# An AdaLN transformer block: a reordered opening, the row-of-ones fill by transfer, and split projections issued as one block

**Profile.** How to read it: one execution, slowest core, us unless ns; L and a number is a source line. 1 busy time by engine, 2 the same in 40 slices (tenths; PEclk the granted TensorE clock), 3 DMA queues, 4 the chain that set the end, 5 groups by cost and what they waited for, 6 DMA issues and landing times.

```text
span 1205.4 us, 19120 instructions
## 1 busy us (share of the span) xinstructions
PE 1148.4 (95%) x6720; PEld 529.7 (44%) x6720; DVE 854.2 (71%) x2252; ACT 769.5 (64%) x1583; POOL 196.5 (16%) x350
## 2 busy tenths in 40 slices
PE   4689999999999999999999999999999999999988
PEld 4433444533445443334454544454344443333357
DVE  4679877878778888872467667787877888876020
ACT  3455775477764768767665477547776466877841
POOL 2333221112110111101132142111211001110020
PEclk9788999999999999999989999999999999999999
DMA  6900040002200002100114104000210000000000
GB/s 220 122 10 2 3 65 1 20 17 47 22 1 9 28 1 46 22 1 1 36 24 45 52 33 66 2 18 1 50 17 2 9 11 1 2 1 1 1 18 18
DMA packets 32113, 31.52 MB, mean 26 GB/s; under 512 B 4369, under 2 KB 31249, under 8 KB 32017
## 3 DMA queue, kind: packets, MB, share of 16 engines
q1 hardware_dynamic: 30992, 29.38, 12.7%
q10 hardware_dynamic: 1024, 0.92, 0.3%
HBM read 10.10 MB, written 4.19 MB: 12 GB/s over the span
## 4 chain that ended last, share of the span: by engine, by line
PE 80%; ACT 8%; DVE 2%; issue 1%; DMA 1%; SPq 0%; POOL 0%; DVEq 0%; POOLq 0%; ACTq 0%
PE psum L1108 21%; PE psum L1123 18%; PE psum L1092 17%; PE psum L1204 9%; ACT probs L883 4%; PE psum L1074 3%; PE psum L1075 3%; PE psum L1076 3%; PE psum L1189 2%; ACT xn L891 1%; PE psum L1176 1%; PE psum L1159 1%; ACT hT L924 1%; PE psum L1180 1%; ACT o_sb L898 1%
## 5 line engine op out<-in xcount | busy, mean ns | idle before, releaser
L883 ACT ACTIVATE probs<-psum 128x512 f32<-128x512 f32 (+3 forms) x1280 | 610.0, 539 | 339.4 <-PE psum L1092 336.4
L959 DVE TENSOR_REDUCE row_max<-psum 128x1 f32<-128x512 f32 x768 | 506.5, 685 | 84.4 <-PE psum L1123 80.6
L1123 PE MATMUL psum<-k_stack,q_stack 96*128 96x512 bf16 (+3 forms) x1280 | 398.7, 354 | 6.4 <-DMA q_stack<-part 2.2
L1092 PE MATMUL psum<-q_stack,k_stack 98*128 98x512 bf16 (+3 forms) x1280 | 383.9, 352 | 8.5 <-issue 4.5
L964 DVE CUSTOM_DVE_ANT_0 scratch<-psum,causal 128x128 bf16<-128x128 f32 (+3 forms) x512 | 243.4, 485 | 89.5 <-issue 61.8
L1108 PE MATMUL psum<-probs,values 128*32 128x512 f32 (+3 forms) x2560 | 302.7, 545 | 3.0 <-POOL probs L846 1.4
L846 POOL TENSOR_SCALAR_AFFINE_SELECT probs<-probs 128x256 f32<-128x256 f32 x256 | 105.8, 416 | 792.2 <-ACT probs L883 791.1
L1123 PEld LDWEIGHTS psum<-k_stack,q_stack 96*128 96x128 bf16 x1280 | 111.9, 98 | 255.1 <-ACT probs L883 80.9
L1092 PEld LDWEIGHTS psum<-q_stack,k_stack 98*128 98x128 bf16 x1280 | 120.3, 98 | 179.5 <-ACT probs L883 48.0
L1204 PE MATMUL psum<-wdown_g,relu 128*128 128x256 f32 x512 | 130.3, 383 | 0.0
L1204 PEld LDWEIGHTS psum<-wdown_g,relu 128*128 128x128 f32 x512 | 94.7, 191 | 19.9 <-issue 1.5
(11 more groups left out here) (89 smaller groups left out, 635.9 us busy)
## 6 DMA issues: line engine op xcount, KB each, us to landing
q_stack<-part SPq DMA_DIRECT2D x96, 128.0 KB, 4.6
xs<-x SPq DMA_DIRECT2D x8, 512.0 KB, 4.1
out<-xs SPq DMA_DIRECT2D x16, 256.0 KB, 2.1
k_stack<-part SPq DMA_DIRECT2D x42, 64.0 KB, 2.8
wdown_g<-w_down SPq DMA_DIRECT2D x2, 1024.0 KB, 8.9
relu<-w_mod SPq DMA_DIRECT2D x1, 1024.0 KB, 7.7
probs<-w_up SPq DMA_DIRECT2D x1, 1024.0 KB, 10.3
relu<-w_mod ACTq DMA_DIRECT2D x1, 512.0 KB, 5.5
```

Source lines behind the costliest of these rows:

```text
L883: nc.scalar.activation(probs[:, u % PROBS, h, first:], psum[:, bank_of[step], first:], ACT.Exp, scale=SCALE).then_inc(s_exp, 1)
L959: nc.vector.tensor_reduce(to, psum[:, bank, :], AX_X, ALU.max).then_inc(s_max_free, 1)
L1092: nc.tensor.matmul(psum[:, bank_of[step], first:], k_stack[0:SHIFT_ROWS, g, slices(key_tile(c, j))], q_stack[0:SHIFT_ROWS, c % 2, GH * g + ...
L1123: nc.tensor.matmul(psum[:, bank_of[step], 0:wide], q_stack[0:ROWS, c % 2, GH * g + m, slices(i)], k_stack[0:ROWS, g, keys:keys + wide], st ...
```

**Old kernel.**

| what | value |
|---|---|
| median of 3 runs | 1206.65 us (1205.73 to 1208.43) |
| the profiled execution: its own time, and its span | 1207.16 us, 1205.4 us |
| PE busy | 1148.4 us (95%) |
| DVE busy | 854.2 us (71%) |
| ACT busy | 769.5 us (64%) |
| POOL busy | 196.5 us (16%) |
| PE busy in 0 to 15 us, 15 to 45, 45 to 80 | 5.71, 21.30, 23.22 us |
| DVE busy in the same stretches | 4.32, 13.94, 27.47 us |
| PE busy in 80 to 200 us, 200 to 400, 400 to 600 | 115.45, 198.60, 199.36 us |
| PE busy in 600 to 900 us, 900 to 1150, 1150 to 1206 | 289.68, 249.28, 45.77 us |
| granted TensorE clock in 15 to 45 us, 45 to 80 | 0.77, 0.80 of full speed |

**Task.**

```python
B, S, DIN, DIM = (1, 1024, 256, 256)
NH, NKV = (16, 4)
HD = DIM // NH
...
q = (x @ wq.T).reshape(b, s, NKV, GS, HD)
k = (x @ wk.T).reshape(b, s, NKV, HD)
v = (x @ wv.T).reshape(b, s, NKV, HD)
scale = jnp.asarray(HD ** 0.5, x.dtype)
att = jnp.einsum('bsgmd,btgd->bgmst', q, k) / scale
causal = jnp.triu(jnp.ones((s, s), bool), 1)
att = jnp.where(causal, -jnp.inf, att)
att = jax.nn.softmax(att, axis=-1)
ctx = jnp.einsum('bgmst,btgd->bsgmd', att, v).reshape(b, s, DIM)
return ctx @ wo.T
...
h = jax.nn.relu(jnp.einsum('bsh,hi->bsi', hidden_states, W1) + b1)
return jnp.einsum('bsi,ih->bsh', h, W2) + b2
...
x = L0_attn_x        # (2, 2048, 256), float32
mod = (_silu(L0_c) @ L0_wmod).reshape(L0_c.shape[0], 6, 1, -1)
sa, ca, ga, sb, cb, gb = (mod[:, 0], mod[:, 1], mod[:, 2], mod[:, 3], mod[:, 4], mod[:, 5])
ga = (2 * (ga >= 0) - 1) * jnp.maximum(jnp.abs(ga), 0.25)
gb = (2 * (gb >= 0) - 1) * jnp.maximum(jnp.abs(gb), 0.25)
h = _layernorm(x, axis=-1) * (1 + ca) + sa
x = x + ga * _L0_attn_ref(h, L0_attn_wq, L0_attn_wk, L0_attn_wv, L0_attn_wo)
h = _layernorm(x, axis=-1) * (1 + cb) + sb
x = x + gb * _L0_ffn_ref(h, L0_ffn_W1, L0_ffn_b1, L0_ffn_W2, L0_ffn_b2)
```

**Modification.** The shift rows of ones of `k_stack` are written by two DMAs from a small tile of ones, and no longer by a VectorE memset. The first chunk's key parts are stacked by SyncE's queue, as all others are, and no longer by ScalarE's. In `intro` the second chunk's layer norm stands behind the first chunk's kv and first q projection, and its normalisation and transposes behind the whole of the first chunk's projections; the second part of the modulation, the gates and the transposes come into `intro`, and `begin` has the maxima of the first round directly behind the second chunk's kv projection. A fill of q, kv or up is one step of six matmuls, no longer two steps of three; the model's costs are doubled to match. All steps behind the opening are ordered anew by `fit`.

```diff
--- before.py
+++ after.py
@@ -74,7 +74,7 @@
 
 
 SPLIT = ("q", "kv", "up")
-PIECES = {"q": DH, "kv": DH, "wo": 2, "up": DH, "down": MT}
+PIECES = {"wo": 2, "down": MT}
 GATE_STEPS = 5
 PROBS = 3
 SCALES = 6
@@ -122,7 +122,7 @@
     if step[0] == "values":
         return 4 * columns(step[1], step[3])
     if step[0] == "fill":
-        return (3 if step[1] in SPLIT else 4) * CHUNK if step[1] in PIECES else 2 * CHUNK
+        return 6 * CHUNK if step[1] in SPLIT else 4 * CHUNK if step[1] in PIECES else 2 * CHUNK
     return 0
 
 
@@ -195,7 +195,7 @@
         if what in ("xT", "hT"):
             when.append(self.get("xn", "1" if what == "xT" else "2", c))
         elif what == "kv":
-            when.append(self.get("h", "xT", c, piece))
+            when.append(self.get("h", "xT", c, DH - 1))
         elif what == "v":
             when.append(self.get("vT", c))
         elif what == "oT":
@@ -205,7 +205,7 @@
         elif what == "wo":
             when.append(self.get("ctxT", c, DH - 1))
         elif what == "up" and n == 0:
-            when.append(self.get("h", "hT", c, piece))
+            when.append(self.get("h", "hT", c, DH - 1))
         elif what == "down" and n == 0 and piece < MT // 2:
             when.append(self.get("relu", c, 2 * piece + 1))
         return max(when)
@@ -281,7 +281,7 @@
         elif kind == "fill":
             _, what, c, n, piece = step
             if what in SPLIT:
-                cost = 690
+                cost = 1380
             else:
                 cost = 866 if what in PIECES else 470
             done = self.on_pe(cost, ready)
@@ -350,7 +350,7 @@
 
     def project(c):
         steps = fill("kv", c, 1) + fill("q", c, 1) + [("middle", "kv", c, 0)]
-        return steps + fill("q", c, DH)[DH:] + [("middle", "q", c, 0)] + fill("v", c, 1) + [("middle", "q", c, 1)]
+        return steps + fill("q", c, DH)[1:] + [("middle", "q", c, 0)] + fill("v", c, 1) + [("middle", "q", c, 1)]
 
     def stats(kind, c):
         return [(kind, c, i) for i in range(CT)]
@@ -437,16 +437,16 @@
             middle.insert(spot, ("scale", b, n))
 
     intro = [("load", 0), ("load_raw", "qkv"), ("load_mod",), ("load", 1), ("load_raw", "up"), ("load", 2),
-             ("load", 3), ("load_back", 0)]
+             ("load", 3), ("ones",), ("load_back", 0)]
     intro += stats("ln1", 0) + [("split", "qkv")] + stats("xn1", 0) + fill("mod", 0, 1)
-    intro += fill("xT", 0, DH) + [("ones",)] + stats("ln1", 1) + stats("xn1", 1)
-    intro += fill("kv", 0, 1) + fill("q", 0, 1) + [("middle", "kv", 0, 0), ("middle", "q", 0, 0)]
-    intro += fill("q", 0, DH)[DH:] + fill("v", 0, 1) + [("middle", "q", 0, 1), ("split", "up")]
-
-    begin = fill("mod", 0, 2)[1:] + fill("gate", 0, B) + fill("xT", 1, DH) + [("gates",)]
-    begin += fill("kv", 1, 1) + fill("q", 1, 1)
-    begin += maxima(0, 0) + [("negmax", 0, 0), ("maxrows", 0, 0), ("middle", "kv", 1, 0)]
-    begin += [("middle", "q", 1, 0)] + fill("q", 1, DH)[DH:] + fill("v", 1, 1) + [("middle", "q", 1, 1)]
+    intro += fill("xT", 0, DH) + fill("kv", 0, 1) + fill("q", 0, 1) + stats("ln1", 1)
+    intro += [("middle", "kv", 0, 0), ("middle", "q", 0, 0)] + fill("q", 0, DH)[1:] + fill("v", 0, 1)
+    intro += [("middle", "q", 0, 1)] + stats("xn1", 1) + fill("xT", 1, DH)
+    intro += fill("mod", 0, 2)[1:] + fill("gate", 0, B) + [("gates",), ("split", "up")]
+
+    begin = fill("kv", 1, 1) + maxima(0, 0) + [("negmax", 0, 0), ("maxrows", 0, 0)] + fill("q", 1, 1)
+    begin += [("middle", "kv", 1, 0), ("middle", "q", 1, 0)] + fill("q", 1, DH)[1:] + fill("v", 1, 1)
+    begin += [("middle", "q", 1, 1)]
 
     kept = fill("down", last - 1, CT // 2)[MT:]
     steps = [("fill", "oT", *rounds[-1], 0)] + kept[:2] + fill("ctxT", last, DH) + kept[2:3] + fill("wo", last, CT // 2)
@@ -564,6 +564,7 @@
         ident = sb("ident", [P, P])
         ident_b = sb("ident_b", [P, P], BF16)
         causal = sb("causal", [P, CHUNK])
+        ones = sb("ones", [GROUPS * SLOTS * CT, P], BF16)
         mhalf = sb("mhalf", [P, CT])
         mone = sb("mone", [P, DH, B])
 
@@ -626,6 +627,7 @@
         s_o = sem("o_copied")
 
         s_const = sem("constants_ready")
+        s_row = sem("row_of_ones_ready")
         s_ones = sem("shift_rows_of_keys_ready")
         s_cleared = sem("constants_cleared")
         s_cexp = sem("cond_exp_ready")
@@ -729,10 +731,15 @@
                         sp.dma_start(raw, src.rearrange("(k p) n -> p k n", p=P)).then_inc(s_raw[step[1]], DMA)
                     if step[1] == "up":
                         sp.dma_start(bup[:], b_up).then_inc(s_raw["up"], DMA)
+                elif kind == "ones":
+                    sp.wait_ge(s_row, 1)
+                    for r in range(ROWS, SHIFT_ROWS):
+                        sp.dma_start(k_stack[r:r + 1, :, :].rearrange("a g (t n) -> a (g t) n", n=P), ones[:])\
+                            .then_inc(s_ones, DMA)
                 elif kind == "load_mod":
                     sp.dma_start(wmod[:, :, 2 * D:], w_mod.rearrange("(k p) n -> p k n", p=P)[:, :, 2 * D:])\
                         .then_inc(s_wmod[1], DMA)
-                elif (splits(step) or kind == "middle") and step[1:3] != ("kv", 0):
+                elif splits(step) or kind == "middle":
 
                     what, c = step[1:3]
                     n = column(step)
@@ -771,6 +778,7 @@
             nc.gpsimd.memset(causal[:], 0.0).then_inc(s_cleared, 1)
             nc.gpsimd.memset(mhalf[:], -0.5).then_inc(s_const, 1)
             nc.gpsimd.memset(mone[:], -1.0).then_inc(s_const, 1)
+            nc.gpsimd.memset(ones[:], 1.0).then_inc(s_row, 1)
             pool.wait_ge(s_cleared, 3)
             for m in (ident, ident_b):
                 nc.gpsimd.affine_select(out=m[:], in_=m[:], compare_op=ALU.not_equal, fill=1.0, base=0,
@@ -864,13 +872,6 @@
                 bank = bank_of[step]
                 nc.scalar.activation(part[0][:, n, :], psum[:, bank, :], ACT.Copy).then_inc(s_hi, 1)
 
-            def stack_first_keys(p, written):
-
-                act.wait_ge(written, 1)
-                for r in (r for r, q in enumerate(K_PARTS) if q == p):
-                    act.dma_start(k_stack[slices(r, HD), :, slices(0, CHUNK)],
-                                  part[p][P // 2:P, DH, :]).then_inc(s_stack[DH], DMA)
-
             for step in plan:
                 kind = step[0]
                 if kind == "scores":
@@ -906,10 +907,6 @@
                     wait_drained(act, *step[1:])
                     n = column(step)
                     nc.scalar.activation(part[1][:, n, :], rest[:, n, :], ACT.Copy).then_inc(s_mid, 1)
-                    if step == ("middle", "kv", 0, 0):
-                        stack_first_keys(1, s_mid)
-                    elif step == ("middle", "q", 0, 0):
-                        stack_first_keys(2, s_lo)
                 if not ends(step):
                     continue
                 _, what, c, n, _ = step
@@ -931,8 +928,6 @@
                     wait_filled(act, step)
                     nc.scalar.activation(vT[:], psum[0:P // 2, bank, :], ACT.Copy).then_inc(s_vT, 1)
                     split_high(step, DH)
-                    if c == 0:
-                        stack_first_keys(0, s_hi)
                 elif what == "ctxT":
                     wait_filled(act, step)
                     nc.scalar.activation(ctxT[:, n, :], src, ACT.Copy).then_inc(done, 1)
@@ -946,8 +941,6 @@
 
         @block.vector
         def _(dve):
-            pair_of_ones = float(np.array([0x3F803F80], np.uint32).view(np.float32)[0])
-
             for step in plan:
                 kind = step[0]
                 if kind == "max":
@@ -998,8 +991,6 @@
                         dve.wait_ge(s_ln, lns.at(step, -1))
                         nc.vector.tensor_scalar(neg_mean[:], mv[:, :, 0], -1.0, None, ALU.mult).then_inc(s_ln, 1)
                         nc.vector.tensor_scalar(var_eps[:], mv[:, :, 1], EPS, None, ALU.add).then_inc(s_var, 1)
-                elif kind == "ones":
-                    nc.vector.memset(k_stack[ROWS:SHIFT_ROWS, :, :].bitcast(F32), pair_of_ones).then_inc(s_ones, 1)
                 elif step == ("split", "qkv"):
                     for n, (parts, raw, _) in enumerate(split_weights("qkv")):
 
@@ -1085,7 +1076,7 @@
 
                         pe.wait_ge(s_negrow, negrows.at(("maxrows", c, g)))
                         if (c, g) == (0, 0):
-                            pe.wait_ge(s_ones, 1)
+                            pe.wait_ge(s_ones, 2 * DMA)
                     if h == 0 and unit_no[(c, g, j)] >= PROBS:
 
                         assert place[("values", *units[unit_no[(c, g, j)] - PROBS])] < place[step]
@@ -1158,13 +1149,14 @@
                     for i in range(CT):
                         last = nc.tensor.transpose(to[:, slices(i)], xn[:, i, slices(n)], ident[:])
                 elif what in ("q", "kv"):
-                    if what == "kv":
-                        pe.wait_ge(s_h, hs.at(fill_end("xT", c, piece)))
```

(18 more changed lines are left out.)

**Estimate beforehand.** From 80 us on TensorE's work was taken as the limit; before that it is not, and the opening's losses are paid in full. Sum: 1206.65 - 5 (opening) - 1 (undivided products) = 1200.6 us, range 1195.5 to 1205.5.

**Effect.** Faster: a run takes 0.55% less time than it did.

The changed kernel takes 1200.11 us (median of 6 runs, 1199.12 to 1202.57), the kernel before 1206.54 us (6 runs, 1205.73 to 1209.35). The ratio is 0.9945, with a 95% interval of 0.9931 to 0.9959, so it is some 6.6 us faster. The profiled execution has a span of 1199.5 us.

The account below looks back on a forecast made before the run.

Parts of the forecast that it names:

- its two terms: The new opening, counted as 5 us faster, and the undivided products, given 1 us.
- The opening's first part: Opening: TensorE's 5.8 us wait for vT and 2.9 for h_part go, a 4 us wait appears; about 4.7 us gained.
- The step that failed: Opening: VectorE's gates end about 3.5 us earlier than 47.4, first maxima follow at once, first score matmul near 58.5 us.
- Entering a piece costs nothing: Split products: entering a piece already costs nothing (two matmuls in 0.44 us), so undivided products bring little, given 1 us.
- The order, taken as noise: Everything behind the opening: its new order can move the time 2 us either way.
- The way to the slow side: First chunk and second sequence's start: blocks of six matmuls starve ScalarE and VectorE; opening's gain lost, 1210 us; slower 0.09.

**Why the time was right and its two terms were not.**

**The outcome and its main cause.** The kernel became 6.6 us faster (ratio 0.9945, 0.9931 to 0.9959). The larger part comes with the whole up products, through the new order that they give the plan: with only the up products undivided the kernel was 4.3 us faster (ratio 0.9964), with only q and kv undivided it was not faster (1.0003), and with all three and the old opening 3.3 us (0.9973). The new opening alone brought 2.0 us (0.9983). The prediction named 1200.6 us and 1200.11 came, but it put 5 us on the opening and 1 us on the products. Two errors of size cancelled, and that the time came out within 0.5 us was luck.

**The opening's first part held.** The prediction said that the first chunk's vT (its values, not yet transposed) would no longer stand behind the second chunk's normalisation, that TensorE's waits of 5.8 us for vT and of 2.9 us for the second chunk's h_part (the split parts of its normalised tokens) would go, and that TensorE would wait some 4 us for that normalisation. In the trace vT moved from 27.15 to 18.33 us, both waits are gone, and the new one is 5.3 us, 1.3 more than forecast.

**The step that failed.** The prediction let the gates end at about 44 us and the first score matmul start near 58.5. They ended at 47.9, and the score matmul started at 63.12 us, 0.7 us before the old time. The gates did start earlier, at 39.06 us and not 42.73, and with the lengths of the old trace they would have ended at 43.7. But the prediction did not ask what GpSimd would do beside them in the new place. There GpSimd's split of the up weights (40.84 us, 5.26 long) ran into them, and a step of 0.69 us took 4.87; TensorE waited 6.8 us behind it. With that split moved to where VectorE is idle, and all matmuls in the same order, the step took 0.69 us again, the wait 2.7, and the first score matmul came at 59.21 us, close to the forecast. The kernel then had a ratio of 0.9920 (0.9898 to 0.9942) to the kernel before. That is about 3.0 us under the changed one, and 2.0 + 3.0 would be the opening's 5 us; but the two intervals just overlap, so the 3.0 is a rough size, and what is firm is the 3.9 us at the first score matmul.

The same meeting was already in the trace before. The first h_part difference there started at 40.58 us, inside GpSimd's split (37.14 us, 4.52 long), and took 1.62 us where it takes 0.69 when alone:

```profile
37.14 4.52 POOL L833 TENSOR_TENSOR wup<-probs,wup 128x2048 fp32r<-128x2048 f32 x1 [0.64 <-ACT wup L903]
...
40.58 1.62 DVE L1057 TENSOR_TENSOR h_part<-hT,h_part 128x512 fp32r<-128x512 f32 x1 [5.52 <-ACT h_part L927]
```

Some 0.9 of the 2.9 us that TensorE waited for h_part were this. The change did not remove the collision; it moved it onto a step on the longer path. The Trainium skill, page "SBUF — State Buffer", section "SBUF: two separate sides", says that VectorE and GpSimd share one pair of ports under an exclusive lock, which whichever starts first keeps for its whole instruction. By that section it concerns VectorE instructions in a two-port mode, and those with two SBUF inputs beside a GpSimd instruction that reads SBUF. The traces agree: the blocked steps end 0.55 us (41.78 + 4.87 against 40.84 + 5.26) and 0.54 us (40.58 + 1.62 against 37.14 + 4.52) after GpSimd's does.

**Entering a piece costs nothing.** The prediction read this from the spacing of matmuls, and it held: in the third and fourth chunk, which run at the full clock in both traces, the kernel takes 361.49 us before and 361.61 after, with half as many entries into split products. TensorE's busy time falls by 0.8 us there and its idle time grows by 0.9.

**The order, taken as noise, was the gain.** The prediction gave the new order behind the opening "2 us either way" and put nothing for it in the sum; with the up products whole it brought 4.3 us. What it could have asked is what stands between a chunk's q product and its first maxima at the one place where the time is short: the second sequence's start, where a chunk has only four tiles of keys. Before, the sixth chunk's first maxima caught up with the transfers of its queries, and TensorE stood still for 2.2 us. Whole up products put more matmuls in between. From the end of the q product to the maxima, the wait left out, TensorE took 11.5 us before, 11.5 with the opening alone and 10.2 with q and kv whole, and then waited 2.2, 1.3 and 2.9 us. With up whole it took 13.3 us and waited 0.3, and in the changed kernel and with all three whole it took 13.7 and 13.6 and did not wait. Where there was a wait, the two add up to 12.8 to 13.7 us: about so long the way into `q_stack` takes here, and the work in between has to be as long.

**What stays open.** How the new order brings more than the wait is not shown. With up whole the wait fell by 1.9 us, and the kernel was 4.3 us faster. Part of the rest goes with the granted clock. The timed runs of the kernel with up whole had a granted clock of 0.9814 on average, those of the kernel before on the same chip 0.9795, and among the runs of one kernel those with the higher clock are the faster (the kernel before took 1207.6 us on average at 0.977 and 1204.6 at 0.982). At an equal clock the difference is smaller: runs at 0.979 took 1204.2 us on average (2 runs) beside 1206.7 (11), at 0.980 1202.4 (2) beside 1205.3 (2), at 0.982 1202.0 (3) beside 1204.6 (5), that is 2.5 to 2.9 us less. Whether the new order brings the higher clock, or chance, no run here tells. Single traces do not settle it either: the fifth and sixth chunk took 210.26 us before and 210.25 with q and kv whole, 206.53 in the changed kernel, 205.35 with all three whole and 205.74 with up whole, but 206.20 with the opening alone, which has pieces. The granted clock in them differs (0.96 and 0.99 before, 0.98 and 1.00 with up whole and with the opening alone).

**The way to the slow side did not come.** The prediction feared that blocks of six matmuls would starve ScalarE. The idle time in front of the up products' ReLU did grow, from 26.2 to 60.8 us in all, but ScalarE is busy 64% of the time and does not set the end.

**What to carry to other kernels.**

When steps move on one engine, lay the new timeline of its neighbour beside them: the times of VectorE steps on SBUF tiles, taken from one place, may not hold where GpSimd runs something long next to them, and a free stretch of VectorE is the place for a long GpSimd operation. In a plan that a model orders, the size of the units changes what stands between a transfer's issue and its first reader; look for the place where that distance is shortest, and count it. A total that comes out right does not show that its terms are right: part the change and time the parts.

**What the runs showed of the hardware.**

One GpSimd operation on 128x2048 elements held up a VectorE step of 0.69 us until it ended, and made it 4.87 us. It goes the other way too: a two-input VectorE step that had started first (40.52 us, 1.23 long) was not slowed at all, and GpSimd's operation, started beside it at 40.84, took 5.26 us in place of 4.50 to 4.52. GpSimd's spans in a profile are rough, but these were the same with the opening alone (5.26) and with the split moved (4.50). That the earlier VectorE step caused the longer span was not tested by itself.

Not every VectorE step is held up. In the changed kernel a step that reads PSUM kept its usual length inside a GpSimd operation:

```profile
49.46 0.69 DVE L1029 TENSOR_TENSOR rest<-psum,part 128x512 f32<-128x512 f32 x1
...
49.26 1.17 POOL L846 TENSOR_TENSOR part<-rest,part 128x512 bf16<-128x512 f32 x1 [3.15 <-ACT part L909]
```
